# A selective-scan layer and eight experts: four chunks of 128 tokens, two states to a scan instruction, y summed by adding transposes

**Trace summary.** How to read it: one execution, slowest core, us unless ns; L and a number is a source line. 1 busy time by engine, 2 the same in 40 slices (tenths; PEclk the granted TensorE clock), 3 DMA queues, 4 the chain that set the end, 5 groups by cost and what they waited for, 6 DMA issues and landing times.

```text
span 156.7 us, 2251 instructions; the slowest of 8 cores (155.0 to 156.7 us)
## 1 busy us (share of the span) xinstructions
PE 123.3 (79%) x735; PEld 98.2 (63%) x735; DVE 115.5 (74%) x285; ACT 83.8 (54%) x210; POOL 63.0 (40%) x57
## 2 busy tenths in 40 slices
PE   4589790006998777778776999999999899999990
PEld 4467680004644222437764588888969799999980
DVE  0397799599699999975999999999925882311164
ACT  3274941579893955163562768654422279445501
POOL 4002399306876664800063488887940000000000
PEclk9968998555599999699999689999999999999999
DMA  3679489880003404030000000000000001000001
GB/s 109 151 98 336 155 322 234 266 264 13 0 4 134 134 0 134 0 134 0 0 4 4 0 0 0 4 0 0 0 0 4 0 2 36 4 0 0 4 0 34
DMA packets 6106, 10.12 MB, mean 65 GB/s; under 512 B 1263, under 2 KB 2894, under 8 KB 6094
## 3 DMA queue, kind: packets, MB, share of 16 engines
q1 hardware_dynamic: 5806, 9.32, 20.1%
q10 hardware_dynamic: 288, 0.66, 1.6%
HBM read 9.67 MB, written 0.29 MB: 64 GB/s over the span
## 4 chain that ended last, share of the span: by engine, by line
PE 48%; DVE 33%; issue 6%; ACT 6%; DMA 3%; SPq 1%; DVEq 0%; ACTq 0%
PE opsum L763 12%; DVE hst L896 10%; PE ypsum L664 7%; DVE vb L885 4%; PE ypsum L763 4%; DVE sp L856 3%; DMA rows<-in_L_ffn_b 3%; ACT aring L479 3%; DVE wrh L1071 3%; PE vb L651 3%; PE hpsum L704 2%; PE hpsum L705 2%; PE hpsum L708 2%; PE work L607 2%; DVE sp L862 2%
## 5 line engine op out<-in xcount | busy, mean ns | idle before, releaser
L383 POOL TENSOR_TENSOR pring<-hst,cb 128x512 f32<-128x512 f32 x32 | 40.9, 1281 | 36.5 <-DVE hst L896 21.6
L651 PE MATMUL vb<-xd,pick 88*128 88x256 f32 x64 | 17.9, 367 | 19.3 <-DVE hst L896 19.3
L479 ACT ACTIVATE aring<-delta,Amat 128x256 f32<-128x256 f32 x64 | 27.5, 499 | 6.7 <-DVE delta L872 6.1
L651 PEld LDWEIGHTS vb<-xd,pick 88*128 88x128 f32 x64 | 11.3, 211 | 30.2 <-DVE hst L896 26.4
L664 PE MATMUL ypsum<-pring,ident 128*128 128x512 f32 x50 | 29.3, 680 | 0.1
L518 ACT ACTIVATE hb<-hpsum,cols 128x256 f32<-128x256 f32 x40 | 17.4, 470 | 14.0 <-PE hpsum L708 13.9
L763 PE MATMUL opsum<-w,hb 128*128 128x128 f32 x184 | 24.2, 275 | 0.0
L763 PEld LDWEIGHTS opsum<-w,hb 128*128 128x128 f32 x184 | 22.5, 191 | 1.0 <-ACT hb L518 0.5
L885 DVE TENSOR_TENSOR vb<-du,vb 128x512 f32<-128x512 f32 x32 | 21.6, 680 | 1.5 <-PE vb L651 1.5
L896 DVE TENSOR_TENSOR_SCAN hst<-aring,hst,vb 128x256 f32<-128x256 f32 x32 | 21.9, 729 | 0.0
L896 DVE TENSOR_TENSOR_SCAN hst<-aring,vb 128x256 f32<-128x256 f32 x32 | 20.0, 667 | 0.0
(11 more groups left out here) (159 smaller groups left out, 213.0 us busy)
## 6 DMA issues: line engine op xcount, KB each, us to landing
cb<-c_dram SPq DMA_DIRECT2D x8, 512.0 KB, 4.3
hst<-in_L_ffn_W SPq DMA_DIRECT2D x2, 1024.0 KB, 9.9
hst<-in_L_attn_conv_w ACTq DMA_DIRECT2D x1, 512.0 KB, 6.4
xs<-in_L_attn_x SPq DMA_DIRECT2D x2, 128.0 KB, 4.3
out_x<-xn SPq DMA_DIRECT2D x4, 64.0 KB, 1.6
hst<-in_L_attn_W_in ACTq DMA_DIRECT2D x1, 128.0 KB, 3.3
wz<-in_L_attn_W_in SPq DMA_DIRECT2D x1, 128.0 KB, 3.5
wout<-in_L_attn_W_out SPq DMA_DIRECT2D x1, 128.0 KB
```

Source lines behind the costliest of these rows:

```text
L383: pool.tensor_tensor(pring[:, i % RP, :, :], hst[:, n, :, :], cb[:, n, :].unsqueeze(1).broadcast_to([P, NH, CHUNK]), ALU.mult).then_inc(pr ...
L479: act.activation(aring[:, i % RA, h, :], delta[:, h, span(c)], ACT.Exp, scale=Amat[:, h, n:n + 1]).then_inc(exp_done, 1)
L651: last = pe.matmul(vb[i % VB][:, h, :], pick[:, n, :], xd[:, span(c)], start=True, stop=True)
```

**Starting point.**

| | us |
|---|---|
| time, median of 3 | 167.08 (166.8 to 167.68) |
| span of the profiled execution (its own time is not listed) | 156.7 |
| PE busy | 123.3 (79%) |
| DVE busy | 115.5 (74%) |
| ACT busy | 83.8 (54%) |
| POOL busy | 63.0 (40%) |

**Computes.**

```python
xn = layernorm(layernorm(x), g, b)
xi, z = split(xn @ W_in)                       # 256 channels each
xc = silu(causal_depthwise_conv(xi, 4 taps) + conv_b)
dt_lo, B, C = split(xc @ W_xp)                 # 8, 16, 16 columns
delta = softplus(dt_lo @ W_dt + dt_bias); A = -exp(A_log)
h[t] = h[t-1] * exp(delta[t] * A) + delta[t] * xc[t] * B[t]     # 256 channels x 16 states
y = (sum over states of h * C + xc * D_skip) * silu(z)
x1 = x + layernorm(y @ W_out + layernorm(x))
f = layernorm(x1)                              # mixture of experts on f
w = softmax over the top 2 of (f @ W_router + b_router)
o = sum_e w[e] * (relu(f @ W1[e] + b1[e]) @ W2[e] + b2[e])      # all 8 experts, 512 hidden
out = x1 + layernorm(o)
```

**Patch.**

- There are four chunks of 128 tokens, of the same kinds of work.
- One scan instruction covers two states and both halves (512 elements). The decay at the first element of each 128 is zero, and the carried state times its decay is added to the drive's first elements by one small DVE instruction for each pair, from a product made ahead.
- GpSimd multiplies a pair by C and adds its two states in place; TensorE adds transposes of the sums to y in PSUM, so that y lies with tokens on partitions; the gated y is turned back before the output projection.
- Both expert layers are plain fp32 matmuls; the splitting of W1, of the router's weights and of the experts' input is gone. A chunk's experts run during the scans of the next two chunks, or behind the last scan.
- The first chunk's convolution is done by DVE, tap by tap, the weights of the others are folded by GpSimd, and GpSimd makes delta and du of chunks 1 to 3.

```diff
-CHUNK = 256
+STEPS = 32            # per chunk, and new tables of order
     def scan(c, p):
-        for h in range(NH):
-            start = 0.0 if c == 0 else hst[:, n, h, CHUNK - 1:CHUNK]
-            dve.tensor_tensor_scan(hst[:, n, h, :], aring[:, i % RA, h, :], vb[i % VB][:, h, :], start, ...)
+        dve.tensor_tensor_scan(hst[:, 2 * p:2 * p + 2, :, :]..., aring[:, i % RA, :, :, :]..., vb_flat[i % VB][:, :], 0.0, ...)
+    def carry(c, pairs):
+        dve.tensor_tensor(carried[:, c, ns, :], a_first[...], hst[:, ns, :, P - 1], ALU.mult)
+    def add_carry(c, p):
+        v = vb[i % VB][:, :, :, 0]
+        dve.tensor_tensor(v, v, carried[:, c, 2 * p:2 * p + 2, :], ALU.add)
     def decay(c, p, q):
-        act.activation(aring[:, i % RA, h, :], delta[:, h, span(c)], ACT.Exp, ...)           # 256 elements
+        act.activation(aring[:, i % RA, s, h, 1:P], delta[:, h, c * P + 1:(c + 1) * P], ACT.Exp, ...)   # 127
     def relu(c, e):
-        act.activation(hb[..., f, :], hidden_bank(c, u)[:, 0:CHUNK], ACT.Relu, ...)          # 256 elements
+        act.activation(hb[..., f, :], hidden_bank(c, e)[:, f * P:(f + 1) * P], ACT.Relu, ...)    # 128
     def sum_states(c, p):
-        pe.matmul(ypsum[:, :, :], ident[:, :], pring[:, (NST * c + n) % RP, :, :], ...)
+        for h in range(NH):
+            pe.matmul(ypsum[:, h * P:(h + 1) * P], pring[:, i % RP, s, h, :], ident[:, :], is_transpose=True, start=False, ...)
     def layer1(c, e):
-        split_product(bank[:, 0:CHUNK], (w1h[...], w1l[...]), (xfh[:, span(c)], xfl[:, span(c)]))
+        pe.matmul(hidden_bank(c, e)[:, f * P:(f + 1) * P], w1[:, e, f * P:(f + 1) * P], xft[:, c, :], start=True, stop=True)
     # DVE, ahead of the first scan
-    for k in range(W1_LOADS):
-        w1_part_high(k)
-    dve.tensor_copy(wrh[:, :], wrt[:, :])
+    conv_first()      # 8 instructions of 128x128
```

More of the change, by code:

```diff
@@ L46 @@
-PAIRED = ((1,), (2, 3, 4, 5, 6, 7))
+STEPS = 32
+AHEAD = {1: {'act_silu': 4,
+     'pe_xdbl': 12,
+     'act_xdbl': 7,
+     'low': 17,
+     'pe_dt': 17,
+     'act_soft1': 16,
+     'ratio': 22,
+     'act_soft2': 17,
+     'step_size': 25,
+     'act_decay': 26},
+ 2: {'pe_dt': 2, 'act_soft1': 3, 'ratio': 4, 'act_soft2': 7, 'step_size': 8, 'act_decay': 27},
+ 3: {'pe_dt': 1, 'act_soft1': 3, 'ratio': 3, 'act_soft2': 4, 'step_size': 10, 'act_decay': 23}}
+BEHIND = {0: {'pe_sum': 4,
+     'gate': 4,
+     'pe_turn_y': 4,
+     'act_turn_y': 3,
+     'pe_out': 4,
+     'resid': 6,
+     'act_rs1': 4,
+     'x1': 7,
+     'act_rs2': 5,
+     'xf': 12,
+     'pe_turn_f': 9,
+     'act_turn_f': 8,
+     'pe_router': 12,
+     'top_two': 15,
+     'act_route': 12,
+     'softmax': 15,
+     'pe_wr': 15,
+     'act_wr': 16,
+     'pe_b2': 17,
+     'act_b2': 17},
+ 1: {'pe_sum': 1,
+     'gate': 5,
+     'pe_turn_y': 3,
+     'act_turn_y': 4,
+     'pe_out': 5,
+     'resid': 7,
+     'act_rs1': 6,
+     'x1': 9,
+     'act_rs2': 8,
+     'xf': 9,
+     'pe_turn_f': 10,
+     'act_turn_f': 10,
+     'pe_router': 10,
+     'top_two': 10,
+     'act_route': 13,
+     'softmax': 13,
+     'pe_wr': 14,
+     'act_wr': 14,
+     'pe_b2': 14,
+     'act_b2': 14},
+ 2: {'pe_sum': 2,
+     'gate': 5,
+     'pe_turn_y': 3,
+     'act_turn_y': 1,
+     'pe_out': 3,
+     'resid': 6,
+     'act_rs1': 3,
+     'x1': 7,
+     'act_rs2': 7,
+     'xf': 9,
+     'pe_turn_f': 8,
+     'act_turn_f': 11,
+     'pe_router': 9,
+     'top_two': 11,
+     'act_route': 11,
+     'softmax': 11,
+     'pe_wr': 12,
+     'act_wr': 13,
+     'pe_b2': 15,
+     'act_b2': 19},
+ 3: {'pe_sum': 1,
+     'gate': 5,
+     'pe_turn_y': 2,
+     'act_turn_y': 2,
+     'pe_out': 2,
+     'resid': 6,
+     'act_rs1': 2,
+     'x1': 6,
+     'act_rs2': 3,
+     'xf': 7,
+     'pe_turn_f': 7,
+     'act_turn_f': 6,
+     'pe_router': 9,
+     'top_two': 10,
+     'act_route': 6,
+     'softmax': 10,
+     'pe_wr': 15,
+     'act_wr': 16,
+     'pe_b2': 24,
+     'act_b2': 24}}
@@ new lines, in mamba_moe_kernel, with halves @@
+        vb = [ps(f"vb{k}", [P, 2, NH, P]) for k in range(VB)]
+        vb_flat = [v[:, :, :, :].rearrange("p s h t -> p (s h t)") for v in vb]
+        ypsum = ps("ypsum", [P, 512])
+        hpsum = [ps(f"hpsum{k}", [P, 512]) for k in range(2)]
+        opsum = ps("opsum", [P, 512])
+        work = ps("work", [P, 512])
+        def halves(bank):
+            return bank[:, 0:DI].rearrange("p (h t) -> p h t", h=NH)
+        x_loaded = [sem("x_loaded0"), sem("x_loaded1")]
+        rows_loaded, late_loaded = sem("rows_loaded"), sem("late_loaded")
@@ new lines, in last_in_hidden_bank, with expert_bank, last_in_expert_bank @@
+        def last_in_hidden_bank(c, e):
+            same = [E * k + v + 1 for k in range(c + 1) for v in range(E) if E * k + v < E * c + e
+                    and hidden_bank(k, v) is hidden_bank(c, e)]
+            return max(same, default=0)
+        def expert_bank(c, e):
+            return ypsum if c == LAST and e % 2 == 1 else opsum
+        def last_in_expert_bank(c, e):
+            same = [E * k + v + 1 for k in range(c + 1) for v in range(E) if E * k + v < E * c + e
+                    and expert_bank(k, v) is expert_bank(c, e)]
+            return max(same, default=0)
@@ L287, in mamba_moe_kernel, with experts_at @@
+        def experts_at(steps, s):
+            return [e for e in range(E) if steps[e] == s]
         block = ctx.enter_context(nc.Block())
@@ new lines, in store_c, with load_c @@
+            def store_c(g):
+                sp.wait_ge(c_copied, g + 1)
+                sp.dma_start(c_dram[:, group(g)], xdc[C_ROW:C_ROW + NST, group(g)]).then_inc(c_stored, 16)
+                sp.wait_ge(c_stored, 16 * (g + 1))
+            def load_c(c):
+                if c >= CBUF:
+                    sp.wait_ge(product, NP * (c - CBUF + 1))
+                for half in range(2):
+                    ns = slice(half * NST // 2, (half + 1) * NST // 2)
+                    sp.dma_start(cb[:, c % CBUF, ns, :], c_dram[ns, span(c)].partition_broadcast(P)
+                                 ).then_inc(c_loaded[c % CBUF], 16)
@@ L344, in _ @@
+            for k in range(2):
+                es = slice(k * E // 2, (k + 1) * E // 2)
+                sp.dma_start(w2[:, es, :, :], W2[es].rearrange("e (f p) n -> p e f n", p=P)).then_inc(w2_loaded, 16)
+            for c in range(CBUF, NCH):
+                load_c(c)
+            for c in range(NCH):
+                sp.wait_ge(out_ready, c + 1)
+                sp.dma_start(out[span(c), :], xo[:, c, :]).then_inc(out_stored, 16)
+            sp.wait_ge(out_stored, 16 * NCH)
         @block.gpsimd
@@ new lines, in _ @@
+            pool.wait_ge(conv_loaded, 16)
+            for h in range(NH):
+                hs = slice(h * P, (h + 1) * P)
+                for k in range(TAPS):
+                    tap = conv_raw[:, :].rearrange("p (c k) -> p k c", k=TAPS)[:, k, hs]
+                    last = pool.tensor_tensor(wconv[:, k, hs], win[:, hs], tap, ALU.mult)
+                last.then_inc(w_folded, 1)
+                if h == 0:
+                    pool.wait_ge(wdt_high, 1)
+                    pool.tensor_tensor(wdt_l[:, :], wdt_raw[:, :], wdt_h[:, :].bitcast(F32), ALU.subtract).then_inc(wdt_low, 1)
@@ new lines, in residual_input, with skip_weights @@
+            def residual_input():
+                pool.wait_ge(rs_ready, 8)
+                for i in range(NCH):
+                    last = pool.tensor_scalar(xh[:, i, :], xs[:, i, :], mv[:, i, 0:1], rs[:, 0, i:i + 1], ALU.subtract, ALU.mult)
+                last.then_inc(xh_ready, 1)
+            def skip_weights():
+                pool.wait_ge(late_copied, 1)
+                for h in range(NH):
+                    last = pool.tensor_scalar(diag[:, h, :], ident[:, :], late_cols[:, DSC + h:DSC + h + 1], None, ALU.mult)
+                last.then_inc(diag_made, 1)
@@ new lines, in relu @@
+            def relu(c, e):
+                act.wait_ge(h_filled, E * c + e + 1)
+                if E * c + e >= HID:
+                    act.wait_ge(o_filled, E * c + e - HID + 1)
+                if E * c + e == 0:
+                    act.wait_ge(late_copied, 1)
+                for f in range(FC):
+                    u = FC * e + f
+                    act.activation(hb[:, (E * c + e) % HID, f, :], hidden_bank(c, e)[:, f * P:(f + 1) * P], ACT.Relu,
+                                   bias=late_cols[:, B1C + u:B1C + u + 1]).then_inc(relu_done, 1)
@@ L600, in conv_in @@
-            def conv_in(c):
-                pe.wait_ge(xnT_ready, c + 1)
-                for h in range(NH):
-                    if c == 0:
-                        pe.wait_ge(w_folded, h + 1)
-                    for k in range(TAPS):
-                        last = pe.matmul(in_bank(c, h)[:, h, :], wconv[:, k, h * P:(h + 1) * P],
-                                         xnT[:, k + c * CHUNK:k + (c + 1) * CHUNK], start=(k == 0), stop=(k == TAPS - 1))
-                    last.then_inc(u_filled, 1)
```

(174 more changed lines are left out.)

1057 lines of the change are left out of this document (459 added, 598 removed), and 12 rows, old and new, of tables (EXPERT, HIDDEN, LAYER1, LAYER2).

**Outcome.** The edit cost 6.1% of the run time.

| | before | after |
|---|---|---|
| time, median | 167.38 us (four executions) | 177.57 us (177.12 to 177.69, four executions) |
| ratio after / before | | 1.061, 95% interval 1.057 to 1.065 |
| span of the profiled execution | 156.7 us | 175.8 us |
| PE / DVE / ACT / POOL busy | 123.3 / 115.5 / 83.8 / 63.0 us | 127.7 / 109.9 / 112.5 / 83.4 us |

The change makes the kernel 6.1% slower. In 36 of the 37 executions of the kernel before that were timed beside the experiments (and in seven of the last experiment's eight), two to eight cores ran at a granted clock near 0.79 and spanned up to 167 us; the one without such cores took 158.5 us and its cores, like those of the profiled execution, spanned 155 to 157, so the changed kernel, none of whose cores fell back in this way, is held against 158.5 too: 19.1 us, or 12%, slower.

The account below looks back on a forecast made before the run. The prediction took three stretches to make the span: the start, the scans and the end. 24 + 88 + 30 = 142 us, with 10.4 between span and time 152.5; predicted 152 us, range 144 to 162.

Parts of the forecast that it names:

- The start, 24 us: Before the first scan: W1 splitting deleted, short DVE convolution, half the softplus; scan starts near 24 us, 12 to 13 less.
- The end, 30 us: Behind the last scan: chain about 10, eight experts 14.2, last sum to store about 4; 30 us instead of 44.
- The scans, 88 us: First to last scan: DVE saves 2 to 4 us, repaid for carries; more experts and ScalarE work; 88 instead of 76.
- ScalarE's extra instructions: In the scans: decays and relus twice as many at half the length, some 20 us more of ScalarE in all.
- The 10.4 us between span and time: Outside the span: 10.4 us added to the summed span of 142 to give the time.
- The way to slower: Scans: fixed orders of three nearly full engines interlock, 3.7 us a pair instead of 2.9; scans 107, time 172; slower 0.09.

Follow-up runs that it names:

- the last experiment: Router's small tiles that DVE writes and rereads put in PSUM, against the changed kernel with C contiguous: 161.35 us in one execution, median of all eight 165.62.

**Why the prediction was wrong.**

The prediction was 152 us, faster; the measured time is 177.57, slower. It summed 24 us up to the first scan, 88 for the scans, 30 behind them and 10.4 between span and time. The changed kernel shows 24.2, 120.9, 30.7 and 1.8 (177.6 less a span of 175.8). Two terms hold, and two fail. The kernel became slower mainly because the loads of C, read in pieces of 512 bytes, came late: with C contiguous again it took 168.0 us.

- **The start, 24 us: held, in part by luck.** Without the splitting of W1, with a short convolution and half a softplus, the first scan starts at 24.20 us. Before, it started at 34.45 in DVE's timeline; the prediction took 36.8 from the chain of waits, which passes through a later scan. So the saving was 10.2 us and not 12 to 13, and the two errors cancel in the 24.
- **The end, 30 us: held.** From the last scan's end to the last instruction it is 30.7 us, against 43.9 before. Its parts hold as well: 11.4 us to the first matmul of the last chunk's experts (about 10 forecast), 15.3 for the experts (14.2), and 3.9 from the start of their last addition to the end (about 4).
- **The scans, 88 us: failed by 33 us.** This is the step that turned the sign. It priced instructions, at lengths from rows, and put at nothing both the transfer that the scans' products need and the waits of one engine for another. DVE's busy time did fall (scans 38.7 us against 41.9), but DVE stood still. Two causes were found.
  - **The main cause is the layout of C in DRAM.** In pieces of 512 bytes a load of C took 15.9 us in the median, where pieces of 4 KB had taken 4.3. C of the first chunk is needed right behind the first scan, at 25 us, and was there at 35. GpSimd's first product waited 14.5 us for it, and TensorE, whose fixed order has the sum over the states ahead of the next chunk's projections, waited 7.8 us for the product. With C contiguous again, and nothing else changed, the loads took 5.3 us, the kernel 168.0 us instead of 177.6 and the first chunk's scans 23.7 us instead of 32.7. The cores of the changed kernel's own profile differ in the same sense: those that waited longest for C for under 10 us spanned 167 us, those that waited 14 us and more 174 to 176. The new layout stands in the change's code, and the prediction passed over it. In the kernel before, C's loads, issued from 18.4 us on, took at most 8.7 us and were there well ahead of the first scan at 34.45; the earlier start took that slack away.
  - **The second cause is DVE waiting for GpSimd on SBUF in the router.** Small DVE instructions on two to eight columns took 0.7 to 1.2 us while GpSimd ran its products and sums, one behind the other on DVE's path between two scans. It was felt mainly in two of the four routers: five such instructions took 4.1 us in the first chunk's, 2.4 in the second's and 1.0 in the last chunk's, where GpSimd is idle. With the same instructions' tiles in PSUM they took 0.15 to 0.24 us each, chunks 1 and 2 lasted 26.5 and 27.7 us instead of 30.9 and 31.2, and the kernel took 161.35 us (one execution) against 168.0 with contiguous C alone. The Trainium skill's GPSIMD Engine Reference, section 1 (Specifications), says that GpSimd's SBUF interfaces are shared with VectorE, with contention for DVE instructions in a 2-port mode or with two SBUF inputs. The trace agrees: the instruction with iota and m1 both in SBUF took 1.19 us beside GpSimd's work, 0.24 with m1 and the index in PSUM, and 0.23 at the end, where GpSimd is idle. The kernel before had the same waits at its start, where GpSimd worked on the low parts of W1 for 10.15 us: DVE's copy of 128x8 router weights took 4.42 us, and a multiplication of the softplus 4.97. The prediction used both rows as costs that go and not as a warning of one that comes.
  - **ScalarE's extra instructions, which the prediction made the cost of this stretch, are not it.** ScalarE's busy time rose from 83.8 to 112.5 us, even more than the 20 us estimated. But with C contiguous, taking 25 us of it away again gained 0.9 us.
  - **The clock was not shown to be a cause.** With C contiguous and filler matmuls in chunks 0 and 1 the granted clock rose from 0.72 and 0.60 to 1.00 and 0.84, and the time from 168.0 to 168.8 us. The filler takes TensorE's time itself, so a small share of the clock is not ruled out.
- **The 10.4 us between span and time: failed by 8.6 us.** It took a profiled execution, in which all cores of the kernel before spanned 155.0 to 156.7 us, from a median of executions in which, as far as they are on record by core, some cores ran at a clock near 0.79 and spanned some 165; it was no fixed overhead. The changed kernel's own difference is 1.8 us, and the kernel before took 158.5 us in the one execution on record without such cores. Alone, this error would have made the forecast too slow.
- **The way to slower** that the prediction named put the scans at 107 us and the time at 172, with 3.7 us for each pair of states of chunks 1 to 3. These pairs did take 3.7 us in the mean (88.2 us for 24). But chunk 0 took 32.7 us, where the 107 leave it 18. The number 172 is near partly by luck, since it has the 10.4 us in it. In-order engines did pass on each wait; but this way gave no source for the waits, and those found are a transfer and a few small instructions.

Against 158.5 us the change costs 19.1 us: the layout of C accounts for 9.5 of them and the router's waits, taken away behind it, for 6.7, and 2.9 are left. So on this footing the changed kernel would not have been faster without both either; 158.5 and 161.35 are one execution each.

What stays open: with both causes taken away the scans take 102.4 us, not 88. In chunk 0, DVE is busy for 14.6 of 23.7 us, and the largest of its waits there is for decays (6.3 us with contiguous C), which stand behind the later chunks' input work in ScalarE's order. No experiment moved that work, and half the number of decays left 5.7 us of it.

**What to carry to other kernels.**

When a change halves a chunk, look at every transfer whose innermost run shrinks with it, and at how early its data is now needed: a speed-up at the start takes away the slack that hid a load. Price small instructions of DVE by what GpSimd does beside them; on DVE's path a 128x8 operation with two SBUF inputs took 1.19 us beside GpSimd's product, and the 512-element scan 1.21. And before adding a span-to-time difference to a forecast, check that the profiled and the timed executions are alike.

**What the runs showed of the hardware that was not expected.**

- Broadcast reads of DRAM into 128 partitions: two loads of 512 KB, 1 MB together, issued at 17.0 us, released GpSimd only at 35.2 us when read in 512-byte pieces at a pitch of 2 KB; read in 4 KB pieces a load landed in 5.3 us in the median. The Trainium skill's DMA: Bandwidth & Descriptors, Specifications, gives 512 bytes as the smallest transfer for line rate. These loads, with all eight cores at work, were three times slower at 512 bytes than at 4 KB (15.9 against 5.3 us), and here the measurement decides; the experiment changed size and pitch together, so it doesn't say which of them costs.
- An fp32 transpose-and-add into PSUM of 128x128 takes 0.22 us for two at full clock in the chain of waits; the ordinary matmuls in their place took 0.45.
- Joining two scans of 256 elements to one of 512 is worth little: 32 joined ones keep DVE busy for 38.7 us, 64 single ones did for 41.9, or 0.1 us a pair, and adding a pair's carry takes 0.15 us.
